# Vectors' tile with 32 samples innermost in a recommendation tower kernel

### Which function is being tuned?

```python
e = jnp.stack([tbl_0[ids[:, 0]], tbl_1[ids[:, 1]],
...
sd = jnp.einsum('bfd,bd->bf', sparse_values, dense_features)
ss = jnp.einsum('bfd,bgd->bfg', sparse_values, sparse_values)
iu, ju = jnp.triu_indices(F, k=1)
pairs = ss[:, iu, ju]
z = jnp.concatenate([dense_features, sd, pairs], axis=1)
...
h = jnp.concatenate([z, r_dense_features], axis=1)
h = jnp.maximum(h @ W_top1 + b_top1, 0.0)
h = jnp.maximum(h @ W_top2 + b_top2, 0.0)
y = h @ W_top3
```

### What was edited?

`vec_t` changes from `[tile, 32 samples, 4 groups, 32 vectors]` to `[tile, 4 groups, 32 vectors, 32 samples]` in each partition. Copies from PSUM now write 32 consecutive samples for each vector and group, where each element stepped by 512 bytes. The operands of the Gram products, one sample's 26 vectors, step by 128 bytes, where they were consecutive. The copy of a lookup is made for each of the two tiles, where one instruction served both.

```diff
-        vec_t = sb("vec_t", [P, TS, JJ, Q, 32])
+        vec_t = sb("vec_t", [P, TS, Q, 32, JJ])
...
-                                vec_t[:, t, jj, q, 1:1 + F], vec_t[:, t, jj, q, 0:GC],
+                                vec_t[:, t, q, 1:1 + F, jj], vec_t[:, t, q, 0:GC, jj],
...
-                    yield (vec_t[:, t, :, :, 1 + lo:1 + hi].rearrange("p j q f -> p f q j"),
+                    yield (vec_t[:, t, :, 1 + lo:1 + hi].rearrange("p q f j -> p f q j"),
...
-                yield (vec_t[:].rearrange("p t j q v -> p (t j) q v")[:, :, :, 1 + f:1 + f + n].rearrange(
-                           "p j q f -> p f q j"),
-                       bank[:, 0:n * TS, :].rearrange("p (f h) s -> p f (h s)", f=n).rearrange(
-                           "p f (q j) -> p f q j", q=Q))
+                for t in range(TS):
+                    yield (vec_t[:, t, :, 1 + f:1 + f + n].rearrange("p q f j -> p f q j"),
+                           bank[:, 0:n * TS, :].rearrange("p (f h) s -> p f (h s)", f=n).rearrange(
+                               "p f (q t j) -> p f q t j", q=Q, t=TS)[:, :, :, t])
...
-            nc.vector.memset(vec_t[:, :, :, :, V:], 0.0).then_inc(s_pad, 1)
+            nc.vector.memset(vec_t[:, :, :, V:].rearrange("p t q v j -> p (t q) (v j)"), 0.0).then_inc(s_pad, 1)
...
-                nc.vector.tensor_copy(vec_t[:, t, :, :, 0].rearrange("p j q -> p q j"),
+                nc.vector.tensor_copy(vec_t[:, t, :, 0],
                                       dense_t[:, :, bass.ds(i * SJ + t * JJ, JJ)]).then_inc(s_dvec, 1)
```

### What does the profiler show before the change?

One profiled execution on the slowest core, in us unless ns is written; L12 is line 12 of the kernel. 1 busy time (PEld: TensorE's weight loads), 2 busy tenths in 40 slices (PEclk: granted clock), 3 DMA queues, 4 the chain that ended last, 5 costly groups with the idle time before them and its releaser, 6 DMA issues.

```text
span 431.3 us, 14322 instructions
## 1 busy us (share of the span) xinstructions
PE 319.9 (74%) x5953; PEld 299.3 (69%) x5953; DVE 224.2 (52%) x717; ACT 172.0 (40%) x337; POOL 308.9 (72%) x314
## 2 busy tenths in 40 slices
PE   2586749495795968787696958978598939868566
PEld 2486639394794957786595948878498838868566
DVE  4577668324692157733495147823478146912331
ACT  2357343316341353427333263426325443414422
POOL 5787787777787777777777777777777778777310
PEclk9989977689895988989698897989679986969769
DMA  8997213242232322242232422332232421321110
GB/s 242 206 258 251 49 49 85 57 135 58 53 74 55 135 58 70 68 134 55 54 80 54 135 55 53 80 134 55 51 86 51 140 54 50 78 55 49 30 36 2
DMA packets 19171, 37.45 MB, mean 87 GB/s; under 512 B 6311, under 2 KB 12107, under 8 KB 19020
## 3 DMA queue, kind: packets, MB, share of 16 engines
q0 software_dynamic: 9824, 20.03, 18.7%
q1 hardware_dynamic: 9324, 17.09, 13.7%
HBM read 33.95 MB, written 0.01 MB: 79 GB/s over the span
## 4 chain that ended last, share of the span: by engine, by line
POOL 69%; issue 23%; PE 4%; DMA 2%; ACT 1%; DVE 1%; POOLq 0%; ACTq 0%
POOL rows L323 69%; PE ps_g L428 1%; DMA z_lo<-gram 1%; PE ps_h L443 1%; DMA ids_all<-in_ids 1%; PE ps_g L409 1%; PE ps_h L453 1%; DMA rows<-in_tbl,ids_cur 1%; DVE gram L503 0%; ACT gram L503 0%; POOLq L315 0%; PE ps_t L364 0%; ACT early L590 0%; DVE z_lo L714 0%; ACT z_hi L609 0%
## 5 line engine op out<-in xcount | busy, mean ns | idle before, releaser
L323 POOL DMA_INDIRECT rows<-in_tbl,ids_cur x304 | 306.3, 1008 | 95.4 <-issue 92.3
L531 ACT COPY vec_t<-ps_t 128x512 f32<-128x512 f32 (+2 forms) x94 | 72.8, 846 | 140.2 <-PE ps_t L364 73.4
L384 PE MATMUL ps_t<-onehot,tab_hi 125*128 125x256 f32 x424 | 109.7, 297 | 13.5 <-DVE onehot L675 11.9
L384 PE MATMUL ps_t<-onehot,tab_lo 125*128 125x256 f32 x424 | 108.0, 293 | 0.0
L675 DVE TENSOR_SCALAR onehot<-ids_row 125x256 fp32r<-125x256 f32 x448 | 104.0, 300 | 4.8 <-ACT ids_row L570 3.0
L384 PEld LDWEIGHTS ps_t<-onehot,tab_hi 125*128 125x128 f32 x424 | 85.9, 203 | 15.0 <-issue 14.8
L364 PE MATMUL ps_t<-ident,rows 128*128 128x128 f32 x304 | 49.6, 304 | 62.4 <-DMA rows<-in_tbl,ids_cur 56.7
L503 DVE COPY gram<-ps_g 26x208 f32<-26x208 f32 x128 | 47.1, 368 | 78.8 <-PE ps_g L409 77.5
L364 PEld LDWEIGHTS ps_t<-ident,rows 128*128 128x128 f32 x304 | 36.3, 152 | 71.7 <-issue 46.2
L384 PEld LDWEIGHTS ps_t<-onehot,tab_lo 125*128 125x128 f32 x424 | 85.9, 203 | 0.0
L409 PE MATMUL ps_g<-vec_t 128*26 128x26 f32 x4096 | 59.7, 206 | 24.4 <-ACT gram L503 9.8
(11 more groups left out here) (50 smaller groups left out, 227.8 us busy)
## 6 DMA issues: line engine op xcount, KB each, us to landing
ids_row<-in_ids_steps SPq DMA_DIRECT2D x7, 896.0 KB
rows<-in_tbl,ids_cur POOLq DMA_INDIRECT x304, 2.6
gram<-in_tbl SPq DMA_DIRECT2D x7, 448.0 KB
z_lo<-gram SPq DMA_DIRECT2D x16, 72.0 KB
early<-in_r_dense_features SPq DMA_DIRECT2D x4, 256.0 KB, 11.6
early<-in_W_top SPq DMA_DIRECT2D x1, 1024.0 KB
ids_row<-in_ids_steps SPq DMA_DIRECT2D x1, 768.0 KB
gram<-in_W_top SPq DMA_DIRECT2D x1, 512.0 KB, 15.8
```

The source lines that it names most:

```text
L323: pool.indirect_dma_start(out=rows[:, t, SLOT[f], :], out_offset=None, in_=tables[f], in_offset=bass.IndirectOffsetOnAxis(ap=ids_cur[:, t, ...
L384: last = nc.tensor.matmul(o, tab[0:PK, x + n, b, :], onehot[0:PK, part, k, :], start=(b == 0 and tab is tab_hi), stop=(b == NK - 1 and tab ...
L531: last = copy(*views)
```

### How fast was the old version?

| what | value |
|---|---|
| median of 3 runs | 434.3 us (431.13 to 434.37) |
| profiled execution, its own time | 433.63 us |
| span of the profile | 431.3 us |
| TensorE busy | 319.9 us (74%) |
| GpSimd busy | 308.9 us (72%) |
| VectorE busy | 224.2 us (52%) |
| ScalarE busy | 172.0 us (40%) |
| Gram products (L409), busy | 59.7 us in 4,096 records |
| copies to `vec_t` (L531), busy | ScalarE 72.8 us, VectorE 32.0 us |
| chain that ended last | GpSimd's gathers (L323) 69%, issue 23% |

### What did the forecast say?

The prediction took GpSimd as the bound, so only time behind the last gather counted: 434.3 - 0.2 (copies) + 2.7 (products) + 0.5 (spill) = 437.3 us, range 432.5 to 455.

### Did it help?

The kernel now needs 9.1% more time.

The changed kernel takes 473.09 us (470.9 to 474.75, four runs) against 434.34 us: 1.0906 times the time before, 95% interval 1.0843 to 1.0968. It is slower by 9%, far outside the predicted range of 432.5 to 455 us. The profiled execution took 471.51 us, its span is 469.2 us against 431.3.

The account below looks back on a forecast made before the run.

Parts of the forecast that it names:

- GpSimd bounds the kernel, and waits for nobody.: Whole run: once started, GpSimd waits only 0.3 us between two gathers, besides one 3.0 us wait at the start.
- A slower Gram product costs nothing in the middle of the run as long as TensorE stays ahead of the gathers.: Middle: TensorE, busy 39.0 of 50 us, gets 6.8 more for eight chunks a step and still fits, tightly.
- A stepping record doubles.: Gram products on TensorE: each 26-column record, 13 ns before, doubles; a chunk of 64 takes 1.7 us, four take 6.8.
- copies that were said to pay a quarter for stepping: Row-vector copies: 0.81 us for 384 elements with stepping writes, against an estimated 0.65; the basis for guessing a doubling.
- The tail grows by 3 us.: Behind the last gather: -0.2 us from faster copies, +2.7 from slower products, +0.5 from the tile before the last.
- The forecast for the products: Last tile's four chunks in a row: 6.8 us instead of 4.1, adding 2.7 us to the tail.
- spilled into the tail: The tile before the last may spill 0.5 us of work into the time behind the last gather.
- Copies that write runs are faster, without a gain in the middle.: Row-vector copies: last ones fall from 0.81 to about 0.65 us, gaining 0.2 us; faster copies mid-run gain nothing.
- The strongest way to a clearly slower end: TensorE mid-run: records triple, chunks take 2.6 us, 13.7 us more per step; TensorE becomes the bound, about 455 us.

### Why was the prediction wrong?

The main cause is outside TensorE's own time. With both operands of the Gram products stepping by 128 bytes, TensorE's reading starves the other engines that use the same on-chip memory (SBUF), GpSimd's gathers among them, and the gathers are what sets the end: all 304 together grew from 306.3 to 343.7 us, 37.4 of the 37.9 us by which the span grew. With the new layout and copies kept and only the operands read from consecutive elements again (other numbers, the same work in the same order), the kernel took 432.04 us against 432.77 before, and the instructions that the change does not touch were back at their old lengths (block numbers on ScalarE 1.79 us, one-hots 0.30). What it is in the memory that two operands at this step take away is not shown.

- *GpSimd bounds the kernel, and waits for nobody.* Right, and still so after: 303 pauses of 0.3 us and one wait of 3.0 us, before and after.
- *A slower Gram product costs nothing in the middle of the run as long as TensorE stays ahead of the gathers.* This is the step that failed: its cost was put at nothing in the middle of the run, and it was 37.4 us of longer gathers. TensorE did stay ahead, with 43.9 of 54 us busy. But being off the chain protected only against waits, not against what it does to the instructions on the chain. Where a gather ran beside products and one-hots it took 3.14 us instead of 1.02, beside products alone 1.16 instead of 0.97; the two make 35.9 us.
- *How it reaches GpSimd.* Mostly through VectorE: eight one-hots beside the products took 5.59 us, where they took 1.87. With these eight moved behind the products the kernel took 456.49 us instead of 473.09, and the gathers lost 17.1 us. That a one-hot holds something that GpSimd needs until it ends is the likely reading; the run shows that the overlap matters, not what is held. The Trainium skill (SBUF — State Buffer, Who interferes with whom) says that VectorE and GpSimd share one pair of ports, which an instruction in one of VectorE's two-port modes holds to its end, and that instructions of the one-hots' kind can run in such a mode; the stretched gathers fit that, at 3.14 us beside slow one-hots and 1.02 beside quick ones, but no run isolates it. The same section says that ScalarE never waits on anyone; the trace contradicts it, since ScalarE's block numbers, which run beside the products, took 4.42 us instead of 1.78, and the measurement decides.
- *A stepping record doubles.* Nearly right in size: a tile's four chunks, 256 records, took 6.65 us, against 6.8 forecast. That was luck in part: the doubling was guessed from copies that were said to pay a quarter for stepping, and the copies of 512 elements turned out to pay four fifths (1062 ns against 587). With one element of padding, a step of 132 bytes, the products were busy for 70.0 us, against 106.9 at 128 and 59.7 consecutive, so stepping itself is cheap here, and the distance of 128 bytes is not. With one of the two operands stepping by 128 bytes, and the other consecutive, they were busy for 83.0 or 84.3 us. The Trainium skill (Advanced Engine Details and Errata, SBUF Cachelines) says that an access to a different 16-byte line each time is penalised; the 10 us at 132 bytes agree. By that rule a step of 128 bytes, which also reaches a new line each time, would cost the same; it cost 47 us, and the measurement decides.
- *The tail grows by 3 us.* The forecast for the products was right (4.03 to 6.69 us on the chain, +2.7 as forecast), the sum was not: from the start of the last gather to the end only 0.5 us were added. TensorE's clock, which the forecast left out, gave most of the rest back: the last transposes and the third layer's products on the chain fell from 0.90 and 1.50 to 0.54 and 0.79 us, at a granted clock of 1.00 (2.4 GHz) where 0.50 (1.2 GHz) was granted before, and the first layer's 36 from 5.92 to 4.72 us, at 1.00 instead of 0.74, a mixture of the two levels. These make 2.3 us. In the changed kernel TensorE had run longer products ahead of each of these stretches; that this is the reason is not shown. Nothing of the tile before spilled into the tail: TensorE had been idle for 2.47 us when the last rows came.
- *Copies that write runs are faster, without a gain in the middle.* Right: ScalarE's copy of 512 elements went from 1062 to 587 ns, VectorE's from 1017 to 690, the last two copies of rows from 0.81 to 0.54 us (0.65 forecast), and with these copies and consecutive operands the time was 0.9948 of before (0.9891 to 1.0004).
- *The strongest way to a clearly slower end* was a tripled record and TensorE as the bound, at 455 us. The direction came true and the mechanism did not: the record doubled, and TensorE never bound the kernel.

### What carries over to other kernels?

An engine with time to spare can still slow the chain if its operands step through memory in an awkward distance: look for instructions that the change does not touch and that still became longer, engine by engine, before looking for waits. If a layout needs stepping operands on TensorE, avoid a step of 128 bytes; one element of padding, 132 bytes, brought this kernel from 473.1 to 438.5 us, which is still 1.3% above the kernel before. When gathers are the bound, keep VectorE's long runs of SBUF work away from whatever slows them: eight one-hots a step moved out of the products' way gave back 17.1 us of gathers here.

### What did the runs show of the hardware?

- Stepping by 128 bytes in both operands of TensorE's products slows instructions of other engines that run beside them: block numbers on ScalarE 1.78 to 4.42 us, the second layer's activation 0.47 to 1.58, single one-hots on VectorE up to 2.42 us where 0.55 was the longest.
- It takes both operands: with one stepping by 128 bytes (either one) the block numbers take 1.84 or 1.85 us and the gathers beside products and one-hots 1.00 or 1.01, although the products already cost 22.5 or 23.8 us more than with none.
- The copies of Gram results, which read PSUM and write 26 partitions of SBUF, lost far less beside the products (370 ns on average against 323 away from them on ScalarE, 398 against 367 on VectorE, the longest 0.91 us), so not every instruction is hit alike.
- Four bytes of distance decide: with both operands stepping by 132 bytes the block numbers took 1.81 us and the gathers beside products and one-hots 1.01.
